# ScalarE takes the high half of a weight piece, block tables in five chunks, last query block's steps one chunk later

**Profile.** The page is one execution under the profiler, slowest core; times in us unless marked ns, Lnnn a source line. Parts: engine busy times, 40 slices in busy tenths (PEclk is TensorE's granted clock), DMA queues, the critical chain, the costliest instruction groups (busy, mean ns, idle before and its releaser), DMA issues. The chain is left out here.

```text
span 1263.4 us, 29131 instructions
## 1 busy us (share of the span) xinstructions
PE 1191.1 (94%) x10676; PEld 1014.6 (80%) x10676; DVE 934.1 (74%) x1720; ACT 677.7 (54%) x1072; POOL 469.1 (37%) x378
## 2 busy tenths in 40 slices
PE   1899999999999999999999988769999999999995
PEld 1788888888888888888888877658888888866664
DVE  4879999999999999999999998663333553344442
ACT  2746566666666666566666657334434434444552
POOL 3600004203302311330331134879989600560486
PEclk7999999999999999999999999889999999999998
DMA  9601022022121212221220113546657224661478
GB/s 313 225 17 52 9 55 73 27 60 70 44 59 52 61 43 52 70 64 31 69 77 9 36 43 112 134 126 173 173 151 152 68 78 101 121 111 39 76 146 181
DMA packets 159222, 112.27 MB, mean 89 GB/s; under 512 B 70768, under 2 KB 152944, under 8 KB 159088
## 3 DMA queue, kind: packets, MB, share of 16 engines
q1 hardware_dynamic: 133008, 64.92, 20.4%
q0 software_dynamic: 16256, 36.19, 11.7%
q10 hardware_dynamic: 9824, 9.31, 2.2%
HBM read 59.85 MB, written 37.03 MB: 77 GB/s over the span
## 5 line engine op out<-in xcount | busy, mean ns | idle before, releaser
L860 PE MATMUL ps_out<-val_hi,p_hi 128*128 128x257 f16 x1024 | 282.9, 276 | 5.2 <-DVE x_io L1344 4.1
L860 PE MATMUL ps_out<-val_hi,p_lo 128*128 128x257 f16 x1024 | 280.5, 274 | 0.0
L833 PE MATMUL ps_scores<-qT_hi,kT_lo 128*128 128x256 f16 x1024 | 279.3, 273 | 0.0
L833 PE MATMUL ps_scores<-qT_lo,kT_hi 128*128 128x256 f16 x1024 | 279.3, 273 | 0.0
L833 PE MATMUL ps_scores<-qT_hi,kT_hi 128*128 128x256 f16 x1024 | 279.2, 273 | 0.0
L860 PE MATMUL ps_out<-val_lo,p_hi 128*128 128x256 f16 x1024 | 279.1, 273 | 0.0
L1632 DVE SCALAR_TENSOR_TENSOR ps_ab<-act_a,ps_ab 128x256 f32<-128x256 f32 x213 | 91.4, 429 | 244.7 <-ACT act_a L1184 244.0
L1137 ACT ACTIVATE e_sb<-t_sb,scales 128x1024 f32<-128x1024 f32 x128 | 146.9, 1148 | 170.9 <-DVE t_sb L1479 170.8
L939 PE MATMUL ps_ab<-xs_both,w_both 128*128 128x256 f16 x1800 | 224.4, 276 | 4.0 <-DVE w_both L1625 4.0
L621 POOL TENSOR_SCALAR rstd<-mv 128x2 f32<-128x2 f32 x16 | 14.7, 921 | 556.8 <-DVE mv L1357 556.8
L1184 ACT ACTIVATE act_a<-ps_ab 128x256 f32<-128x256 f32 x213 | 81.6, 383 | 228.5 <-PE ps_ab L939 184.1
(11 more groups left out here) (231 smaller groups left out, 1849.2 us busy)
## 6 DMA issues: line engine op xcount, KB each, us to landing
stage<-in_w_t POOLq DMA_DIRECT2D x24, 768.0 KB, 5.4
stage<-in_adj SPq DMA_DIRECT2D x64, 256.0 KB, 2.8
ys_d<-zero SPq DMA_DIRECT2D x7, 1152.0 KB, 11.7
ys_d<-y_sb ACTq DMA_DIRECT2D x25, 256.0 KB, 3.0
t_sb<-in_x SPq DMA_DIRECT2D x8, 512.0 KB, 8.1
x_io<-in_x SPq DMA_DIRECT2D x16, 256.0 KB, 3.5
x_d<-x_io SPq DMA_DIRECT2D x16, 256.0 KB, 2.2
ys_d<-y_sb ACTq DMA_DIRECT2D x21, 128.0 KB, 2.5
```

The source lines that it names most:

```text
L833: last = pe.matmul(ps_s[n % 2][:, s, :], kT[a][:, c, kt * P:(kt + 1) * P], q_t[w][:, r, c, :], start=(i == 0), stop=(i == len(terms) - 1))
L860: last = pe.matmul(ps_o[q][:, 0:width], (p_hi, p_lo)[a][:, slot, s * QB + q * P:s * QB + (q + 1) * P], val[w][:, kt, 0:width], start=(g == ...
```

**Timings so far.**

| what | value |
|---|---|
| median of 3 runs | 1265.83 us (1264.96 to 1266.84) |
| the profiled execution's own time | 1265.29 us |
| its span in the profile | 1263.4 us |
| TensorE matmul busy | 1191.1 us (94%) |
| VectorE busy | 934.1 us (74%) |
| ScalarE busy | 677.7 us (54%) |
| GpSimd busy | 469.1 us (37%) |
| TensorE busy of 60 us in 790 to 850 us | 41.97 us |
| TensorE busy of 60 us in 850 to 910 us | all |

**Task.**

```python
def gnn(h, adj, Wq, Wk, Wv):
    q, k, v = h @ Wq.T, h @ Wk.T, h @ Wv.T
    mask = adj.T
    scores = where(mask, q @ k.T, -1e30)
    return where(mask, softmax(scores, axis=1), 0) @ v

def ffn(x, gate_w, w1, w3, w2):
    weights, indices = top_k(x @ gate_w.T, 2)
    combine = scatter(softmax(weights), indices)      # (N, 8)
    out = 0
    for e in range(8):
        out += combine[:, e:e+1] * ((silu(x @ w1[e].T) * (x @ w3[e].T)) @ w2[e].T)
    return out

x = x + gnn(layernorm(x), adj, Wq, Wk, Wv)
x = x + ffn(layernorm(x), gate_w, w1, w3, w2)
```

**Change tried.** The third piece's scaling and its high half move from GpSimd to ScalarE, which scales first into the high half and then in place; GpSimd keeps the subtraction that makes the low half. The last query block's steps 13, 14 and 19 stand one chunk later in the streams of ScalarE and VectorE. The 19 parts of the tables are spread over five chunks instead of three (7, 5, 2, 3 and 2 parts instead of 7, 7 and 5). The count that the loads wait for is lowered by the three operations that GpSimd no longer counts.

```diff
@@ sync
-                    sp.wait_ge(s_split, 3 * (PIECES + 1))
+                    sp.wait_ge(s_split, 3 * PIECES)
@@ gpsimd
             memory_free(pool)
-            pool.wait_ge(s_first_w[2], 16)
-            split(staged(2, 2), E - 1, 2)
-            pool.sem_inc(s_first_2, 1)
+            pool.wait_ge(s_ehi, 4)
+            pool.tensor_tensor(split_form(w_all[1], E - 1, 2), staged(2, 2), split_form(w_all[0], E - 1, 2), ALU.subtract
+                               ).then_inc(s_first_2, 1)
+            pool.wait_ge(s_first_2, 1)
             load_piece(pool, weights, stage, 2, s_stage)
@@ scalar
             for n in range(10, 14):
                 step(n, PASSES)
+            act.wait_ge(s_first_w[2], 16)
+            act.activation(split_form(w_all[0], E - 1, 2), staged(2, 2), ACT.Copy, scale=W_SCALE).then_inc(s_ehi, 1)
+            act.wait_ge(s_ehi, 3)
+            act.activation(staged(2, 2), staged(2, 2), ACT.Copy, scale=W_SCALE).then_inc(s_ehi, 1)
             act.activation(scrap[:, :], col(EXP_SCALE), ACT.Silu)
...
-                    if b == 0 and hc == 0:
+                    if b == 0 and hc == 1:
                         step(14, PASSES)
-                    if b == 1 and hc == 1:
+                    if b == 1 and hc == 2:
                         step(19, PASSES)
@@ vector
+            table_at = {0: range(0, 7), 1: range(7, 12), 2: range(12, 14), 3: range(14, 17), 4: range(17, 19)}
...
-                    if k < 2:
-                        step(13 + k, PASSES)
+                    if 1 <= k < 3:
+                        step(12 + k, PASSES)
                     if k == HC:
                         step(18, PASSES)
                     if k == HC + 2:
                         step(20, PASSES)
-                    if HC + 3 <= k < HC + 6:
-                        for part in range((k - HC - 3) * 7, min((k - HC - 2) * 7, 19)):
-                            table(part)
+                    for part in table_at.get(k - HC - 3, ()):
+                        table(part)
```

**Effect.** The kernel needs nearly the same time, 0.13% less.

The changed kernel takes 1263.68 us (median of 19 runs, 1262.52 to 1264.39); the kernel before took 1265.31 us in the 19 runs beside it (1262.83 to 1267.01). The ratio is 0.9987, 95% interval 0.9981 to 0.9993: 0.9 to 2.4 us faster, where 7.3 us were forecast.

What follows compares the result with a forecast made beforehand. TensorE was taken as full outside 790 to 850 us, so the gain is what its gaps there shrink by: 5.5 + 0.8 + 1.0 = 7.3 us, giving 1258.5 us, range 1254.5 to 1263.5 us.

Steps and rivals of the forecast that it cites:

- First gap: TensorE's gap before the experts, hanging on VectorE beside GpSimd: first second product near 801.5 instead of 807.04 us, 5.5 us.
- Second gap: TensorE's gap at step 19: its exponentials and table loads now let one SiLU pass before them, about 0.8 us.
- Third gap: TensorE's gap at the tables' end: split up, they gain 2.4 us, counted as 1 for the fourth unit's late rows.
- worst case: GpSimd's pieces hold three or four more table operations, fourth unit waits: 9 to 10 us lost, 1268 us; slower 0.07.

**Why the prediction was wrong.**

The forecast was 7.3 us, 1258.5 us in all; the change brought 1.6 us.

- **First gap, forecast 5.5 us: right.** With two of GpSimd's three operations on the third piece gone, VectorE's additions and low halves were to end earlier, TensorE to start near 795 us and the first second product to come near 801.5. The trace has 794.77 and 801.26 us, and TensorE was 5.9 us ahead of the kernel before at the sixth chunk of the experts.
- **Missing from the sum: the last block's gate.** TensorE comes to the product with the gate's weights 5.9 us earlier, but the transposes that bring its rows are issued only 3.2 us earlier, and it waits 1.22 us for them, which it did not before. The lead falls to 4.5 us. With the last query block's steps moved and nothing else, TensorE waited 2.01 us there and the kernel gained nothing (1265.92 us beside 1265.85). The prediction had not asked what the earlier TensorE would run into.
- **Second gap, step 19 a chunk later, forecast 0.8 us: it brought 0.15.** One SiLU was to pass before the exponentials and table loads. A cast of 4 numbers per partition, 0.26 us before, lasted 1.63 us until GpSimd's subtraction ended at 816.25 us, and TensorE waited 1.72 us behind it for the ranks (0.35 before).
- **Third gap, the tables in five chunks, forecast a gain of 1.0 us: it lost 1.4. This is the step that failed.** The prediction let the table parts keep the time they had before, and end 1.5 us later by two more chunks' work in between. They grew from 12.7 to 15.4 us, of which only 6.0 is their own, since GpSimd's second regular weight piece (three operations of 1.5 to 3.1 us) now starts 4 us earlier, and nearly every small operation between SBUF tiles that meets such an operation lasts until it ends. The tables ended at 842.0 us although they began 3.4 us sooner, the lead of 4.7 us did not grow, and the fourth unit then waited 1.33 us for its rows, whose load follows the tables: a lead of 3.3 us.
- **Missing from the sum: the routing sums near 993 us.** These small VectorE operations, which prepare the last gathers, come 3.3 us earlier and GpSimd's last piece 3.8, so that the first of them now starts just behind the start of the last subtraction and lasts 3.08 us (0.43 before); the lead falls to 2.0 us.
- The worst case that the prediction named, small VectorE operations that wait under GpSimd's pieces, is the mechanism that decided most of the miss. It was priced at 9 to 10 us and given a small chance, where it should have stood in the sum at some 4 us: by the leads 2.4 at the tables and the rows behind them, 1.3 at the routing sums and 0.65 at the late cast.

The main cause of the measured outcome: TensorE starts on the experts' second products 5.8 us earlier, but GpSimd's weight pieces come earlier as well and hold VectorE's small operations, and with them the tables, the fourth unit's rows and TensorE. The numbers that show it: with one added line that keeps GpSimd's second regular piece back until the tables are done, the changed kernel took 1256.6 us, 9.3 us below the kernel before, and its table parts 6.0 us instead of 15.4; the kernel before with the same line took 1260.3 us, 5.1 below itself without it. So the change is worth 4.2 us, give or take about 1, where those waits are away, and 1.6 where they are not: they account for about 2.6 of the 5.7 us that are missing from the forecast. The rest is read from traces and isolated by no run. In the changed kernel it is the gate's wait for its rows (1.4 us), the late cast (0.65) and the routing sums (1.3). Between the two kernels with the added line, the lead of the changed one falls by 1.5 us at the gate and by 2.1 us where the fourth unit's second product waits for a weight piece that the added line itself makes late.

Of the change's three parts the third piece on ScalarE is all of the gain that shows: alone it took 1263.15 us beside 1265.85. The steps a chunk later took 1265.9 us alone, nothing beyond noise. The tables in three or in five chunks made no difference that the medians show, with GpSimd kept back (1255.7 and 1256.6 us) or not (1264.3 and 1263.7 us); but the ten runs with three chunks and GpSimd free fell into two groups, near 1261 and near 1265 us, for which no cause is shown.

A page of the Trainium skill, "SBUF — State Buffer", section "Who interferes with whom", says that VectorE's second port pair is GpSimd's only one, that this shared pair is an exclusive lock, and that a VectorE operation contends for it if it has two SBUF inputs while GpSimd reads SBUF, or if it is a copy, cast or scalar operation in a two-port mode; of the latter and a GpSimd operation the one that issues first has the pair for its whole length. The traces agree on the length: in the tables of the changed kernel a cast, a scalar operation and two-input operations of 0.16 to 0.29 us lasted up to 3.07, and the single ones ended within 0.15 us of GpSimd's. They do not bear out that the order of issue alone decides: a two-input operation that starts at 828.13 us, 0.2 us before GpSimd's scaling at 828.35, lasts until that scaling ends, though GpSimd's starts are rough in the profile. The same section says that an operation with one SBUF input outside those modes and a reduction do not contend; here the gated product that reads PSUM kept its 0.43 us under GpSimd's pieces, and the reduction at 831.60 us, started under a GpSimd subtraction, its 0.45 us.

**What to carry to other kernels.**

An earlier start of one engine moves every later meeting with the other engines; before its worth is carried to the end, go through the next hundred microseconds and ask which operation now falls beside which. Where VectorE computes something that many others wait for in a chain of small SBUF operations, the length of such a chain is set by what GpSimd does beside it: read the bare lengths (here 6.0 us of 12.7) before moving it, and keep GpSimd's long operations out of it with a wait, which gave the kernel before 5.1 us, three times the 1.6 us of the whole change. A chain whose links are several times longer than their bare lengths is mostly wait, not work, though the profile counts it as busy. And a step moved so that one engine need not wait gains only if what that engine runs into next comes earlier too: here the gate's rows did not.

**What the runs showed of the hardware.**

Meeting a GpSimd operation costs a small VectorE operation up to the whole of it (3.07 us for a cast of 43 numbers that takes 0.17 bare), while GpSimd's own operations beside the tables stay at 1.47 to 1.51 and 3.09 to 3.11 us in the changed kernel. The wait can also begin before that operation does: in the kernel before, a cast started at 839.08 us, while GpSimd was still issuing a DMA (838.89, 0.81 us), and lasted until the scaling behind it, 839.74 to 841.22, had ended. Two long ones side by side fit taking turns. In the kernel before, the two low halves took 1.75 and 3.01 us (1.75 each after the change, when GpSimd had nothing beside them) and GpSimd's scaled copy, started at 793.36, took 2.95 instead of 1.47: it ends 1.33 us behind the first half's end at 794.98, and the second half 1.60 us behind the copy's end at 796.31. Between two GpSimd operations a small one can pass at bare length (a cast of 0.17 us at 838.85 us after, with GpSimd's next operation at 838.87), so that the same table parts cost 12.2, 12.7 or 15.4 us by where they fall.
